# Relative query blocks of the first attention: built by GpSimd into contiguous columns, in place of tiles that DMA fills

## The diff under test

The tile that DMA fills becomes compact: row (i, d) holds, for every head and group, the query of position i, with no zeros in it, and both parts lie in one tile. In every round GpSimd multiplies it by a mask of ones and zeros (`block`, 128 x 8, row (i, d) has its one in column i) into a new double-buffered tile, in which the 128 columns of a group lie side by side. TensorE waits for that ahead of the relative product. The zeroing of the old tiles goes, and VectorE instead of GpSimd zeroes the second buffer of the other query tile.

```diff
-                        "q2": [[sb(f"q_rel_blocks_0_{part}", [P, H, IN, GN], F16, stack=stack) for part in (HI, LO)]],
+                        "q2": [sb("q_by_i_0", [P, 2, H, GN], F16, stack=stack)],
...
+                t["qd2"] = parts("q_blocks_rel", [P, 512])
...
                 for part in (HI, LO):
                     for i in range(IN):
-                        sp.dma_start(t["q2"][bb][part][i * DH:(i + 1) * DH, :, i, :], q2_t[part][:, b, :, i, :]
+                        sp.dma_start(t["q2"][bb][i * DH:(i + 1) * DH, part, :, :], q2_t[part][:, b, :, i, :]
                                      ).then_inc(done, 16)
...
             def gpsimd_first(pool, t):
-                nc.gpsimd.memset(t["q"][0][:, :, :].rearrange("p j s -> p (j s)"), 0.0)
-                for part in (HI, LO):
-                    ins = nc.gpsimd.memset(t["q2"][0][part][:, :, :, :].rearrange("p h i g -> p (h i g)"), 0.0)
-                ins.then_inc(q_zeroed, 1)
+                nc.gpsimd.memset(t["q"][0][:, :, :].rearrange("p j s -> p (j s)"), 0.0).then_inc(q_zeroed, 1)
...
             def gpsimd(pool, t):
                 pool.sem_inc(v_done, NB2)
-                nc.gpsimd.memset(t["q"][1][:, :, :].rearrange("p j s -> p (j s)"), 0.0).then_inc(q_zeroed, 1)
+
+                def q_blocks(it, n):
+                    bb, c, buf = n // NC % 2, n % NC, n % 2
+                    if c == 0:
+                        pool.wait_ge(in_loaded[bb], 16 * in_dmas * (it + n // NB2 + 1))
+                    pool.wait_ge(s_ps, it * NB2 + n + 1)
+                    for i in (HI, LO):
+                        out_ = t["qd2"][buf][i][:, :].rearrange("p (g h i) -> p g h i", g=GC, h=H)
+                        src = t["q2"][bb][:, i, :, GC * c:GC * (c + 1)].rearrange("p h g -> p g h")
+                        ins = nc.gpsimd.tensor_tensor(
+                            out_, src.unsqueeze(3).broadcast_to((P, GC, H, IN)),
+                            block[:, :].unsqueeze(1).unsqueeze(1).broadcast_to((P, GC, H, IN)), ALU.mult)
+                    ins.then_inc(qd_ready, 1)
...
-                rounds(pool, [(1, scale), (2, low_v), (6, sum_heads), (7, low_heads)])
+                rounds(pool, [(0, q_blocks), (1, scale), (2, low_v), (6, sum_heads), (7, low_heads)])
...
+                    pe.wait_ge(qd_ready, it * NB2 + n + 1)
                     for g in range(GC):
...
                                     psum[:, buf * 2 + g // 2, (g % 2) * S + k_0:(g % 2) * S + k_1],
-                                    t["q2"][bb][pq][:, :, :, GC * c + g].rearrange("p h i -> p (h i)"),
+                                    t["qd2"][buf][pq][:, g * P:(g + 1) * P],
                                     tables["kw"][half][pk][:, off:off + k_1 - k_0], start=False, stop=True,
...
-                for part in (HI, LO):
-                    ins = nc.vector.memset(t["q2"][1][part][:, :, :, :].rearrange("p h i g -> p (h i g)"), 0.0)
-                ins.then_inc(q_zeroed, 1)
+                nc.vector.memset(t["q"][1][:, :, :].rearrange("p j s -> p (j s)"), 0.0).then_inc(q_zeroed, 1)
```

More of the change, by code:

```diff
@@ L554, in relative_attention @@
             NPAIR = H // 2
-            q_zeroed, v_padded, s_ps = sem("q_zeroed"), sem("v_padded"), sem("s_ps")
+            q_zeroed, qd_ready, v_padded, s_ps = sem("q_zeroed"), sem("qd_ready"), sem("v_padded"), sem("s_ps")
             max_done, exp_done, recip_done, w_ready = sem("max_done"), sem("exp_done"), sem("recip_done"), sem("w_ready")
@@ L592, in alloc @@
                 t["k"] = t["k"] + [sb("k_pairs_1", [KR, NPAIR, S], F16, stack=stack)]
-                t["q2"] = t["q2"] + [[sb(f"q_rel_blocks_1_{part}", [P, H, IN, GN], F16, stack=stack)
-                                      for part in (HI, LO)]]
+                t["q2"] = t["q2"] + [sb("q_by_i_1", [P, 2, H, GN], F16, stack=stack)]
+                t["qd2"] = parts("q_blocks_rel", [P, 512])
                 t["v"] = t["v"] + [sb("v_b0_1", [P, 2, D], stack=stack)]
@@ L658, in sync @@
                 r_t = r_dr.rearrange("b (t p) s -> p b t s", p=P)
-                sp.wait_ge(q_zeroed, 3)
+                sp.wait_ge(q_zeroed, 2)
                 load(sp, t, 1, 1)
```

## The program it belongs to

```python
q = jnp.einsum('bsh,nhd->bnsd', query, Wq) + bq[None, :, None, :]
k = jnp.einsum('bsh,nhd->bnsd', key, Wk) + bk[None, :, None, :]
v = jnp.einsum('bsh,nhd->bnsd', value, Wv) + bv[None, :, None, :]
attn_1 = jnp.einsum('bnqd,bnkd->bnqk', q, k)
attn_2 = jnp.einsum('bnqd,qkd->bnqk', q, k_bias)      # k_bias[q, k] = pos_k[clip(k - q, -64, 64) + 64]
scores = (attn_1 + attn_2) / jnp.sqrt(jnp.float32(DH))
w = jax.nn.softmax(scores, axis=-1)
values_1 = jnp.einsum('bnqk,bnkd->bnqd', w, v)
values_2 = jnp.einsum('bnqk,qkd->bnqd', w, v_bias)
```

## Where the time went without the edit

| | |
|---|---|
| time, median of 3 | 2667.67 us (2656.79 to 2668.69) |
| profiled execution | 2660.84 us, span 2659.1 us |
| PE busy | 1949.3 us (73%) |
| PE weight loads busy | 1516.0 us (57%) |
| VectorE busy | 1707.7 us (64%) |
| ScalarE busy | 1333.1 us (50%) |
| GpSimd busy | 1084.8 us (41%) |
| line 749, matmuls, 2304 | 175.5 us busy, between 258.3 and 922.6 us of the span |
| line 749, their weight loads | 158.3 us busy |

### Profiler output for the unedited kernel

How to read it: one execution, slowest core, us unless ns; L and a number is a source line. 1 busy time by engine, 2 the same in 40 slices (tenths; PEclk the granted TensorE clock), 3 DMA queues, 4 the chain that set the end, 5 groups by cost and what they waited for, 6 DMA issues and landing times.

```text
span 2659.1 us, 75956 instructions
## 1 busy us (share of the span) xinstructions
PE 1949.3 (73%) x28551; PEld 1516.0 (57%) x28551; DVE 1707.7 (64%) x4023; ACT 1333.1 (50%) x3412; POOL 1084.8 (41%) x764
## 2 busy tenths in 40 slices
PE   0364989988898903965866757777775758899995
PEld 0232877877787803422355435555553747799984
DVE  3955777777687858666777558888886542233244
ACT  0264656555565601376643448898995322233331
POOL 0801444444454422044710016665664318533367
PEclk9697999999999955988987979999998659999998
DMA  6134222222222260000001551222222424334445
GB/s 150 51 110 111 47 52 52 43 48 47 47 44 48 56 205 0 0 0 0 0 0 44 158 111 33 32 47 32 32 45 42 140 46 116 86 89 88 94 108 149
DMA packets 383202, 172.98 MB, mean 65 GB/s; under 512 B 218060, under 2 KB 378342, under 8 KB 382694
## 3 DMA queue, kind: packets, MB, share of 16 engines
q1 hardware_dynamic: 376806, 152.39, 24.9%
q0 software_dynamic: 6144, 16.79, 2.2%
HBM read 87.56 MB, written 62.42 MB: 56 GB/s over the span
## 4 chain that ended last, share of the span: by engine, by line
PE 40%; POOL 18%; issue 17%; DVE 12%; ACT 4%; SPq 3%; DMA 3%; DVEq 1%; POOLq 1%; ACTq 0%
POOL weights L1023 7%; PE psum L1954 6%; PE psum L749 6%; PE psum L733 5%; PE psum L761 3%; PE psum L1966 3%; PE psum L1344 2%; PE psum L1400 2%; POOL xs_dr L1848 2%; POOL job_yg L1857 2%; PE psum L791 2%; PE psum L256 2%; POOL xh L1865 2%; POOL ff_a L1318 2%; POOL gated L1310 2%
## 5 line engine op out<-in xcount | busy, mean ns | idle before, releaser
L685 POOL TENSOR_TENSOR weights<-weights,recip 128x1024 f32<-128x1024 f32 x128 | 242.6, 1895 | 363.4 <-DVE recip L873 363.3
L1023 POOL TENSOR_TENSOR weights<-weights,recip 128x1024 f32<-128x1024 f32 x128 | 242.2, 1892 | 175.0 <-DVE recip L1190 175.0
L837 ACT ACTIVATE weights_t<-psum 128x512 f16<-128x512 f32 x256 | 139.6, 595 | 276.2 <-PE psum L761 276.2
L1138 ACT ACTIVATE weights<-masked_scores,negmax 128x256 f32<-128x256 f32 x512 | 253.2, 503 | 7.4 <-DVE negmax L1185 7.3
L867 DVE TENSOR_REDUCE negmax<-psum 128x4 f32<-128x1024 f32 x128 | 156.7, 1225 | 137.2 <-PE psum L749 137.2
L827 ACT ACTIVATE weights<-psum,negmax 128x256 f32<-128x256 f32 x512 | 236.2, 487 | 7.7 <-DVE negmax L867 7.7
L1076 PE MATMUL psum<-ident,weights 128*128 128x128 f32 x1024 | 144.6, 286 | 120.6 <-POOL weights L1023 115.8
L1865 POOL TENSOR_TENSOR xh<-xh,xh 128x512 f16<-128x512 f32 (+1 forms) x142 | 128.5, 915 | 190.1 <-ACT xh L2011 188.8
L1076 PEld LDWEIGHTS psum<-ident,weights 128*128 128x128 f32 x1024 | 115.4, 146 | 154.7 <-DVE weights_t L1195 128.7
L1179 DVE CUSTOM_DVE_ANT_0 masked_scores<-psum,mask_kept 128x256 f32<-128x256 f32 x512 | 185.7, 419 | 17.1 <-PE psum L1066 16.4
L733 PE MATMUL psum<-k_pairs,q_blocks 96*32 96x256 f16 x4096 | 152.0, 290 | 56.2 <-issue 43.5
(11 more groups left out here) (290 smaller groups left out, 4563.7 us busy)
## 6 DMA issues: line engine op xcount, KB each, us to landing
xs_dr<-zeros SPq DMA_DIRECT2D x6, 1664.0 KB, 14.3
y_dr<-job_y SPq DMA_DIRECT2D x39, 256.0 KB, 2.4
cin<-in_ctx SPq DMA_DIRECT2D x18, 512.0 KB, 3.9
v_b<-v_dr SPq DMA_DIRECT2D x36, 256.0 KB, 3.2
q_dr<-q_part SPq DMA_DIRECT2D x64, 128.0 KB, 1.9
v_dr<-vo SPq DMA_DIRECT2D x16, 512.0 KB, 2.8
k_dr<-k_part SPq DMA_DIRECT2D x64, 128.0 KB, 1.9
q_blocks<-q_dr SPq DMA_DIRECT2D x108, 64.0 KB, 2.7
```

Of the source, the lines that this page charges most:

```text
L685: nc.gpsimd.tensor_tensor(t["w"][n % NW][:, :, :], t["w"][n % NW][:, :, :], t["recip"][:, n % 2, :].unsqueeze(2).broadcast_to((P, GC, S)), ...
L1023: nc.gpsimd.tensor_tensor(t["w"][n % NW][:, :, :], t["w"][n % NW][:, :, :], t["recip"][:, n % 2, :].unsqueeze(2).broadcast_to((P, GC, S)), ...
L1138: ins = nc.scalar.activation(t["w"][n % NW][:, g, :], src, ACT.Exp, bias=t["negmax"][:, n % 2, g:g + 1], accum_out=t["sums"][:, n % 2, g:g ...
```

## Forecast, written ahead of the run

GpSimd was to set the pace instead of TensorE (4.54 us per round): 659 us busy plus waits and batch borders made a stage of about 700 us, 33 us longer, so 2700 us, between 2625 and 2770 us.

## Measured

The edit cost 0.67% of the run time.

The changed kernel took 2682.35 us (median of 7 runs, 2675.73 to 2684.42), the kernel before 2664.04 us beside it (median of 7, 2656.79 to 2668.69): a ratio of 1.0067, with a 95% interval of 1.0049 to 1.0084. It is slower by 18.3 us.

A forecast was written before the change was run, and what follows sets the result against it.

The forecast's parts named there:

- the strided weights: Relative product on TensorE: a strided weight load takes 159 ns, the output product's contiguous one 100 ns.
- the 10 to 25 ns that were forecast: Relative product: saving per matmul, of 67 ns; 2304 matmuls give back 23 to 58 us, nearly all on the path.
- The cost of the multiplication: GpSimd's new block building: 1.17 to 1.59 us each, 299 to 407 us for 256; 1.4 us each was taken.
- the one from GpSimd's busy time to the length of the stage: First attention: GpSimd sets the pace; 659 us busy becomes a stage of about 700 us, 33 us longer.
- 41 us for its waits and the batch borders: First attention: added to GpSimd's 659 us busy time to reach a stage of about 700 us.
- my sum: GpSimd's work: scaling 240.7 us, operations per batch 59.9 us, 256 multiplications at 1.4 us; 659 us busy, stage about 700 us.
- the 667 us that I started from: First attention: approximate length of the stage before the change, as the forecast took it.
- The forecast of a slower kernel: Whole kernel: 2700 us predicted, with chance 0.60 for slower by over 0.5%.
- The rival named in the forecast: GpSimd multiplications cost 0.95 us, busy 544 us, TensorE keeps pace: about 40 us faster; faster by over 0.5% had chance 0.27.
- no part of the steady rounds: The memsets that the change removes: said to lie outside the steady rounds; no saving was given for them.

The follow-up runs named there:

- the gain alone: Changed kernel with the contiguous blocks of two rounds built once and read in all rounds: 2632.16 us, 0.9899 of the kernel before.
- the cost alone: Kernel before plus the two multiplications per round and TensorE's wait for them, into tiles nothing reads: 2718.88 us, 1.0219 of the kernel before.
- the one that waits there for its own first blocks: Changed kernel with the blocks of rounds 0 and 1 built once at the start and read in all later rounds: 2632.16 us.

## Review

### Why the prediction was right and wrong

**What bounds the kernel.** The forecast began with TensorE, whose chain repeated every 4.54 us in the first attention, and with the strided weights. That held. The contiguous weights load in 99 ns instead of 159 ns, and the relative product became busy for 124.3 us instead of 175.5 us, a saving of 51.2 us or 22 ns for each of 2304 matmuls, inside the 10 to 25 ns that were forecast. With the contiguous weights alone, built once, the kernel took 2632.2 us against 2660.1 us: the gain is real, and 28 us of it came through.

**The cost of the multiplication was mis-sized.** I bounded it by 1.17 and 1.59 us and took 1.4 us; it took 1.166 us, as the other GpSimd operation of 512 elements with a float16 input. The inner runs of eight and the broadcasts cost nothing that shows.

**The step that failed is the one from GpSimd's busy time to the length of the stage.** I did name that scaling and building stand in one queue ahead of TensorE, but took no time from it. I held that GpSimd would set the pace because its work per round, 4.7 to 5.5 us, was more than TensorE's 4.54 us, and added 41 us for its waits and the batch borders, with no row behind them. The 4.54 us are of a round with 24 relative matmuls, while GpSimd's figure is the mean of all rounds; the mean for the stage of 667 us is 5.2 us. And GpSimd did not set the pace: its operations in the stage add up to 593 us instead of 659, and it waited 108.9 us for VectorE's reciprocals, where all waits and borders together had 41 us. With the measured 1.166 us my sum gives a stage of 634 us, 33 us shorter than the 667 us that I started from. It became 25 us longer. So an operation taken some 66 us too long in all covered for waits taken some 68 us too short. The forecast of a slower kernel was right, with 18.3 us where I had about 33, but that was luck as much as reasoning.

**What happened.** GpSimd works through its queue in order in every time line read. In it the building of a round's blocks stands behind the scaling of an earlier round, and once per batch also behind the low float16 part of the values or the sum of two parts of the head outputs, while TensorE waits for the blocks ahead of the relative product. TensorE's idle time there rose from 1.0 to 83.9 us, which is more than the 51.2 us saved. The loop of scaling, building, relative product, maximum, exponentials and scaling again lasts 8.96 us for two plain rounds (one scaling began at 512.63 us, the next but one at 521.59 us). Where TensorE has 24 relative matmuls in a round that is no loss: the fifth and sixth round of a batch take 9.07 us together in both kernels. Where it has 12 it is one (4.50 us against 3.83 us in the third). The rounds that meet an operation per batch lose most: 5.57 us against 4.55 us in the fourth, 5.65 us against 4.91 us in the seventh.

**How that is shown.** The main cause is that TensorE waits for blocks that are built late, behind other entries of GpSimd's queue; the sum of GpSimd's work is not the cause. With the same building in every round, but done one round earlier into four buffers and with the low part of the heads moved to the front of the queue, the kernel took 2630.4 us against 2665.5 us before; TensorE's waits for blocks fell to 0.4 us while GpSimd was busier than in the changed kernel (536 against 503 us of 600). The building one round earlier without that move took 2701.7 us: the waits for blocks vanished, and 46.1 us of waits for the low part of the heads came in their place, with the granted clock at 0.50 after a wait of 4.2 us. With only half of the blocks built per round, in the same place of the queue as in the changed kernel, it took 2651.5 us, and 47.3 us of waits for blocks were left: in that place the length of the building counts as well as what stands ahead of it. With the building added to the strided tiles, so that it brought nothing, the kernel took 2718.9 us against 2660.1 us. In the length of the stage the gain alone is 28.4 us and the cost alone 58.0 us, of which 6.7 us come from a zeroing that this kernel kept ahead of its first building; that makes 22.9 us, against the 25.0 us by which the change made the stage longer, so here gain and cost nearly add up.

Moving the low part of the heads without building earlier was not tried, nor building earlier into two buffers. From the first there was little to gain: in the changed kernel TensorE waits for the low part 15.7 us, all of it after the last batch.

**The rival named in the forecast** was that the multiplications cost 0.95 us each, TensorE keeps the pace and the time falls to 2628 us. The condition did not hold: they cost 1.166 us. That the kernel with early building and the low part first took 2630.4 us does not bear the rival out; it got there with the dearer operation, in an order in which TensorE hardly waits for it.

### What to carry to other kernels

Work that is moved to an idle engine is priced by what stands ahead of it in that engine's queue and by what waits behind it, not by the engine's busy time alone; list for each kind of round what the queue holds between the last release and the new result, the rare operations too. Give such work a round of lead, and then look for the next entry that something waits for: one alone of the two moves here made the kernel 1.5% slower, both together 1.3% faster than before. A wait on TensorE is to be counted with the slower matmuls that may follow it: here a wait of 4.2 us was followed by some 6 us at a granted clock of 0.50, while the waits of up to 2.5 us in the changed kernel left the stage at 0.95, as before.

### What the runs showed that was not expected

**The zeroing that went was on the path.** The stage began 4.8 us earlier with the change (251.58 against 256.40 us). In the projections ahead of it, VectorE's normalisation (line 378, four instructions, of some 0.4 us each at the median) does not end until GpSimd's run of operations does. Kernel before, VectorE, then GpSimd (start us, us):

```profile
97.53 23.66 DVE L378 TENSOR_SCALAR xn<-x_sb,mv,rstd 128x256 f32 x4
```

```profile
106.76 6.91 POOL L638 MEMSET q_blocks<- 96x8192 f16 x1
113.62 7.10 POOL L640 MEMSET q_rel_blocks<- 128x4096 f16 x2
```

Changed kernel, the same:

```profile
97.59 16.94 DVE L378 TENSOR_SCALAR xn<-x_sb,mv,rstd 128x256 f32 x4
```

```profile
106.83 6.92 POOL L638 MEMSET q_blocks<- 96x8192 f16 x1
```

Without the two zeroings, 7.10 us together, GpSimd ends at 113.75 instead of 120.72 us, and VectorE at 114.53 instead of 121.19 us. The Trainium skill, in "SBUF — State Buffer", section "Who interferes with whom", says that VectorE's `tensor_scalar` in a two-port mode and GpSimd lock each other out for whole instructions; the trace of the kernel before agrees in that one instruction of line 378 took 16.4 us, through three GpSimd operations in a row, and ended 0.15 us after the third. In which mode it ran no run here shows. Of the other kernels without these zeroings three began the stage at 249.94, 251.25 and 253.53 us, and the one that waits there for its own first blocks at 254.87 us; the two with them began at 256.40 and 257.16 us. So the start comes earlier, but between kernels that are alike up to there it differs by some 4 us, and the 4.8 us are no exact price. I had said that the zeroing was no part of the steady rounds, which is true, and had not looked at what ran beside it.

**A strided weight load took longer than a contiguous one.** The same 128x128 float16 load took 159 ns with columns 64 bytes apart and 99 ns with adjacent ones. The Trainium skill, in "TensorE: Matmul & The Clock Gate", section "Weight-path perf modes — Fast Weight Load (FWL) and DoubleRow", describes the fast load as reading packed or strided columns; here the two are not equally fast, as the load at this stride is 60 ns longer. Whether the strided load ran as a fast load no run here shows.
